# The stage between attention and experts in four interleaved blocks of 512 tokens, and its routing in four chunks

## What was changed

The middle stage becomes a pipeline over four blocks g of 512 tokens. The adapter of block g - 1, the last norm of block g - 2, the projection and the first norm of block g + 1 are placed between the matmuls of block g's feed-forward. The adapter of the last block and the logits of batch entry 0 follow; then come the last norm of block 3 and the logits of entry 1. Statistics and the application of the time norm are split into steps placed apart. The affine part of the second norm is folded into two passes. In the routing, running sums are formed in doubling steps over a padded tile, the two choices are handled in one operation, the search for each slot's expert is one comparison and one reduction, and the list is made in four chunks from float32r tiles with only the token number in them. The gate of a row no longer comes from the list: eight gates are stored behind each row of `h_rows`, come with the gather, and are picked by a product with the slot's expert and a sum.

```diff
             XT = early("XT", [P, DC, N])
             V = early("V", [P, NT, VROW])
+            with nc.sbuf_tensor("lane", [P, 2, NT, P], F32R) as lane:
+                pass
             MN = early("MN", [P, QT, S], BF16)
+            with nc.sbuf_tensor("pick", [P, 2, NT, NHALF], F32R) as pick:
+                pass
             with nc.sbuf_tensor("QF", [P, 16384], F32R) as QF:
                 pass
             arena_qk = early("arena_qk", [P, 16384])
...
+            def first_norm(g):
+                pe.wait_ge(EV["n1"], g + 1)
+                if g >= 2:
+                    pe.wait_ge(EV["he"], g - 1)
+                to_feature(g % 2, 2, NB).then_inc(EV["lt"], 1)
+
+            def last_norm(g):
+                pe.wait_ge(EV["n3"], g + 1)
+                if g >= 2:
+                    pe.wait_ge(EV["he"], g + 1)
+                to_feature(g % 2, 2, XB[g // 2]).then_inc(EV["ht"], 1)
+
...
+            first_norm(0)
+            for g in range(2 * B):
+                for f in range(FC):
+                    expand(g, f)
+                    if f == 2 and g >= 2:
+                        last_norm(g - 2)
+                    if f == 3 and g:
+                        down_in(g - 1)
+                    if f == 6 and g:
+                        down(g - 1)
+                pe.wait_ge(EV["g1"], FC * g + FC)
+                if g >= 2:
+                    pe.wait_ge(EV["nh"], g - 1)
+                contract(g, 0, range(FC))
+                if g:
+                    expert(g - 1)
+                contract(g, 1, range(3))
+                if g:
+                    up(g - 1)
+                contract(g, 1, range(3, FC))
+                if g and g < 2 * B - 1:
+                    project(g + 1)
+                contract(g, 2, range(FC))
+                contract(g, 3, range(2))
+                if g < 2 * B - 1:
+                    first_norm(g + 1)
+                contract(g, 3, range(2, FC)).then_inc(EV["f2"], 1)
 
...
-                logits(b)
-            last_norm(B - 1)
-            logits(B - 1)
+            last_norm(2)
+            down_in(3)
+            down(3)
+            expert(3)
+            up(3)
+            logits(0)
+            rows(range(0, 2))
+            last_norm(3)
+            rows(range(2, 4))
+            logits(1)
+            rows(range(4, 8))
 
             pe.wait_ge(oh_done, 1)
-            flat = oh[2].rearrange("p t e -> p (t e)")
+            flat = oh[:, 2, :, :].rearrange("p t e -> p (t e)")
             mm(ps[:, 1, 0:P], cst(C_TRI), flat, start=True, stop=True)
             mm(ps[:, 1, P:2 * P], ones, flat, start=True, stop=True).then_inc(cnt_mm, 1)
 
             for k in range(2):
-                pe.wait_ge(pick_done, k + 1)
                 for t in range(NT):
-                    last = mm(ps[:, 2, 0:2 * NHALF], lane[:, k, t, :], pick[:, k, t, :, :].rearrange("p w s -> p (w s)"),
-                              start=k + t == 0, stop=k == 1 and t == NT - 1)
+                    if t % (NT // 2) == 0:
+                        pe.wait_ge(pick_done, 2 * k + t // (NT // 2) + 1)
+                    last = mm(ps[:, 2, 0:NHALF], lane[:, k, t, :], pick[:, k, t, :], start=k + t == 0,
+                              stop=k == 1 and t == NT - 1)
             last.then_inc(list_mm, 1)
 
 
...
+            root(1, 0)
+            root(1, 1)
+            first_norm(0)
+            gelu(0, range(FC))
+            first_norm(1)
+            for g in range(1, 2 * B):
+                gelu(g, range(3))
+                if g >= 2:
+                    last_norm(g - 2)
+                gelu(g, range(3, 4))
+                down_in(g - 1)
+                gelu(g, range(4, FC))
+                adapter(g - 1)
+                root(2, g - 1)
+                if g < 2 * B - 1:
+                    root(1, g + 1)
+                    first_norm(g + 1)
+                else:
+                    time_root(0)
+                root(3, g - 1)
+            last_norm(2)
+            down_in(3)
+            adapter(3)
+            root(2, 3)
+            root(3, 3)
+            copy_rows(range(0, 2))
+            last_norm(3)
+            copy_rows(range(2, 4))
+            time_root(1)
             act.wait_ge(smx, 1)
             go(lg, pos, ACT.Exp).then_inc(sme, 1)
-            copy_rows(B - 1)
...
+            def head(g):
+
+                v.wait_ge(EV["wo"], g + 1)
+                link(tt(x_of(g), two_banks(g % 2, 0), row_bo, ALU.add))
+                statistics(1, g, x_of(g))
+                normed(1, g, NB[g % 2], x_of(g))
+
+            def plus_b2(g):
+                link(tt(x_of(g), x_of(g), row_b2, ALU.add))
+
+            def ffn_sum(g):
+                v.wait_ge(EV["f2"], g + 1)
+                tt(x_of(g), x_of(g), two_banks(g % 2, 2), ALU.add).then_inc(EV["x2"], 1)
+
+            def adapter_sum(g):
+                v.wait_ge(EV["up"], g + 1)
+                tt(x_of(g), x_of(g), two_banks(g % 2, 0), ALU.add).then_inc(EV["x3"], 1)
+                v.wait_ge(EV["x3"], g + 1)
+
+            def second_norm(g):
+
+                both = deviation(2, g)
+                for t, (mean, _) in enumerate(both):
+                    last = stt(out_of(g)[:, t, :], x_of(g)[:, t, :], mean, rows4[:, 3, :], ALU.subtract, ALU.mult)
+                link(last)
+                for t, (_, scale) in enumerate(both):
+                    last = stt(out_of(g)[:, t, :], out_of(g)[:, t, :], scale, rows4[:, 4, :], ALU.mult, ALU.add)
+                link(last)
+
+            def time_stats(g):
...
 
             head(0)
...
+            head(1)
+            plus_b2(0)
+            plus_b2(1)
+            ffn_sum(0)
+            for g in range(1, 2 * B + 1):
+                v.wait_ge(EV["xt"], g)
+                link(tt(x_of(g - 1), x_of(g - 1), row_up, ALU.add))
+                if g == 3:
+                    time_stats(0)
+                    time_stats(1)
+                    time_var(0)
+                if g == 4:
+                    time_norm(0)
+                adapter_sum(g - 1)
+                statistics(2, g - 1, x_of(g - 1))
+                second_norm(g - 1)
+                if g < 2 * B - 1:
+                    head(g + 1)
+                statistics(3, g - 1, out_of(g - 1))
+                normed(3, g - 1, x_of(g - 1), out_of(g - 1))
+                if g < 2 * B - 1:
+                    plus_b2(g + 1)
+                if g < 2 * B:
+                    ffn_sum(g)
+            time_stats(2)
+            time_stats(3)
+            time_var(1)
+            time_norm(1)
 
...
+            link(tt(oh[:, 0:2, :, :], cst(C_IOTA, NE).rearrange("p (a o e) -> p a o e", a=1, o=1).to_broadcast((P, 2, NT, NE)),
+                    pif.rearrange("p t (k o) -> p k t o", o=1).to_broadcast((P, 2, NT, NE)), ALU.is_equal))
+            tt(oh[:, 2, :, :], oh[:, 0, :, :], oh[:, 1, :, :], ALU.add).then_inc(oh_done, 1)
+
+            link(tt(prod, oh[:, 0:2, :, :], gate.rearrange("p k (t o) -> p k t o", o=1).to_broadcast((P, 2, NT, NE)), ALU.mult))
+            tt(w8, prod[:, 0, :, :], prod[:, 1, :, :], ALU.add).then_inc(w8_done, 1)
+
+            v.wait_ge(w8_done, 1)
             v.wait_ge(cnt_mm, 1)
-            link(cp(tot.rearrange("p t e -> p (t e)"), ps[:, 1, P:2 * P]))
-            link(v.memset(cum[:, 0, :], 0.0))
-            for t in range(NT):
-                link(tt(cum[:, t + 1, :], cum[:, t, :], tot[:, t, :], ALU.add))
-
-            link(ts(base[:, 0, :], cum[:, NT, :], float(SLOT - 1), 1.0 / SLOT, ALU.add, ALU.mult))
-            link(ts(base[:, 0, :], base[:, 0, :], -(SLOT - 1) / (2.0 * SLOT), None, ALU.add))
-            link(ts(base[:, 0, :], base[:, 0, :], MAGIC, None, ALU.add))
-            link(ts(base[:, 0, :], base[:, 0, :], -MAGIC, float(SLOT), ALU.add, ALU.mult))
-            link(v.memset(base[:, 1, 0:1], 0.0))
-            for e in range(NE):
-                link(tt(base[:, 2, e:e + 1], base[:, 1, e:e + 1], base[:, 0, e:e + 1], ALU.add))
-                if e < NE - 1:
-                    link(cp(base[:, 1, e + 1:e + 2], base[:, 2, e:e + 1]))
-            link(tt(pos.rearrange("p t e -> p (t e)"), ps[:, 1, 0:P], cum[:, 0:NT, :].rearrange("p t e -> p (t e)"), ALU.add))
-            link(tt(pos, pos, base[:, 1:2, :].to_broadcast((P, NT, NE)), ALU.add))
-            for k in range(2):
-                link(tt(prod, pos, oh[k], ALU.mult))
-                link(v.tensor_reduce(place[:, k, :], prod, AX.X, ALU.add))
+            pad = NT // 2
+            link(cp(run[0][:, pad:, :].rearrange("p t e -> p (t e)"), ps[:, 1, P:2 * P]))
+            for n in range(4):
+                src, dst = run[n % 2], run[1 - n % 2]
+                link(tt(dst[:, pad:, :], src[:, pad:, :], src[:, pad - 2 ** n:pad - 2 ** n + NT, :], ALU.add))
+            cum = run[0]
+            link(ts(rounded, cum[:, pad + NT - 1, :], 1.0 / SLOT, (SLOT - 1) / (2.0 * SLOT), ALU.mult, ALU.add))
+            link(ts(rounded, rounded, MAGIC, None, ALU.add))
+            low = NE // 2
```

(195 more changed lines are left out.)

205 lines of the change are left out of this document (40 added, 165 removed).

## The program it belongs to

```python
# x: (2, 1024, 256); everything float32
x = rotate_4_channels(x, theta, phi)
# transformer layer: 16 heads of 16, bias of (2, 16, 1024, 1024), one mask row per batch entry
h = ln(x) * (1 + scale) + shift
x = h + softmax(q @ k.T / 4 + bias, masked) @ v @ Wo + bo
h = ln(x) * g2 + beta2
x = x + gelu2(h @ W1 + b1) @ W2 + b2                  # 256 -> 1024 -> 256, gelu2(x) = x*sigmoid(1.702x)
# adapter of width 64, one expert matrix per batch entry
a = gelu(x @ down_W.T + down_b); a = a @ Wsel.T + bsel + emb
x = ln(a @ up_W.T + up_b + x) * ln_gamma + ln_beta
# mixture of experts: 8 experts 256 -> 1024 -> 256, two per token
h = ln(x) * ln_g + ln_b
h = (h - h.mean(tokens)) * rsqrt(h.var(tokens) + 1e-8) * gamma + beta   # the "time norm", per batch entry
gates, idx = top_2(softmax(h @ router_w)); gates = gates / gates.sum()
out = x + sum over 2 experts of gate * (relu(h @ w1 + b1) @ w2 + b2)
```

## Where the time went without the edit

| stage, by the chain of waits and the timeline | from us | to us | length us |
|---|---|---|---|
| attention | 0 | 649.8 | 649.8 |
| projection of batch entry 0 | 650.1 | 661.1 | 11.0 |
| first norm of it, transposes and scaling | 661.1 | 669.5 | 8.4 |
| feed-forward of batch entry 0 | 669.5 | 724.9 | 55.4 |
| adapter 0, projection 1, norms, first product of the feed-forward of entry 1 | 724.9 | 795.8 | 70.9 |
| second product of entry 1's feed-forward | 795.8 | 823.7 | 27.9 |
| adapter, norms, time norm and logits of entry 1 | 823.7 | 870.9 | 47.3 |
| routing, to the indices of the first gather | 870.9 | 914.2 | 43.3 |
| gathers, transposes, splitting of rows | 914.2 | 923.5 | 9.3 |
| experts | 923.5 | 1218.2 | 294.7 |

### One profiled run, no edit

The page is one execution under the profiler, slowest core; times in us unless marked ns, Lnnn a source line. Parts: engine busy times, 40 slices in busy tenths (PEclk is TensorE's granted clock), DMA queues, the critical chain, the costliest instruction groups (busy, mean ns, idle before and its releaser), DMA issues.

```text
span 1218.2 us, 27787 instructions
## 1 busy us (share of the span) xinstructions
PE 1088.3 (89%) x10267; PEld 864.0 (71%) x10392; DVE 710.3 (58%) x1345; ACT 774.5 (64%) x1433; POOL 618.7 (51%) x470
## 2 busy tenths in 40 slices
PE   3888999999999999989997998797546999999995
PEld 3545777777776777767776476385446999999995
DVE  6645655666565566556664015427575778787872
ACT  3436888888887888868883413413215787877872
POOL 3837777779988777667770000000004454545533
PEclk9989999999999999989999998897557999999998
DMA  8498877899878888877860000001254878778852
GB/s 265 136 409 286 249 250 249 266 324 323 267 262 302 304 277 254 285 255 250 250 191 1 1 1 1 0 1 35 92 201 131 240 207 248 222 231 232 226 144 26
DMA packets 105154, 240.43 MB, mean 197 GB/s; under 512 B 12768, under 2 KB 53728, under 8 KB 105056
## 3 DMA queue, kind: packets, MB, share of 16 engines
q1 hardware_dynamic: 93952, 222.50, 55.5%
q0 software_dynamic: 11104, 16.52, 6.7%
HBM read 218.02 MB, written 18.87 MB: 194 GB/s over the span
## 4 chain that ended last, share of the span: by engine, by line
PE 81%; DVE 7%; DMA 3%; issue 3%; POOL 3%; ACT 2%; SPq 0%; POOLq 0%; DVEq 0%; ACTq 0%
PE ps L951 21%; PE ps L763 20%; PE ps L707 10%; PE ps L696 7%; PE ps L874 5%; PE ps L862 4%; PE ps L689 4%; PE ps L670 2%; POOL arena_b L522 1%; PE ps L839 1%; PE ps L931 1%; PE ps L821 1%; DVE tail L1393 1%; DMA k_parts<-arena_b 1%; DVE arena_pt L1404 1%
## 5 line engine op out<-in xcount | busy, mean ns | idle before, releaser
L1352 DVE CUSTOM_DVE_ANT_0 arena_b<-ps,arena_b 128x1024 f32<-128x1024 f32 x256 | 304.0, 1222 | 161.5 <-PE ps L696 142.7
L1104 ACT ACTIVATE arena_pt<-ps 128x512 f32<-128x512 f32 x512 | 291.1, 594 | 97.7 <-PE ps L763 97.6
L763 PE MATMUL ps<-consts,arena_b 128*128 128x128 f32 x2048 | 285.5, 281 | 1.1 <-ACT arena_pt L1104 0.7
L522 POOL TENSOR_TENSOR arena_b<-arena_b,MN 128x1024 f32<-128x1024 f32 x128 | 274.2, 2142 | 15.5 <-DMA arena_b<-in_fside 13.4
L763 PEld LDWEIGHTS ps<-consts,arena_b 128*128 128x128 f32 x2048 | 219.5, 142 | 84.3 <-issue 73.5
L529 POOL TENSOR_SCALAR arena_b<-arena_b,rowmax 128x1024 f32<-128x1024 f32 x128 | 143.6, 1122 | 122.9 <-DVE rowmax L1352 122.4
L1088 ACT ACTIVATE arena_b<-arena_b,rowmax 128x512 f32<-128x512 f32 x256 | 183.4, 717 | 10.6 <-DVE rowmax L1352 10.6
L594 POOL DMA_INDIRECT out_rows<-ysb,ctxT x46 | 88.3, 1919 | 128.4 <-DVE ysb L1612 118.5
L707 PE MATMUL ps<-arena_pt,V 128*32 128x128 f32 x4096 | 139.0, 277 | 0.0
L707 PEld LDWEIGHTS ps<-arena_pt,V 128*32 128x32 f32 x4096 | 104.6, 110 | 46.2 <-issue 46.0
L579 POOL DMA_DIRECT2D out_rows<-arena_qk x1 | 0.8, 794 | 235.9 <-ACT arena_pt L1148 235.9
(11 more groups left out here) (235 smaller groups left out, 1752.0 us busy)
## 6 DMA issues: line engine op xcount, KB each, us to landing
arena_b<-in_fside SPq DMA_DIRECT2D x256, 512.0 KB, 4.7
arena_b<-in_e_w SPq DMA_DIRECT2D x46, 1024.0 KB, 5.6
q_parts<-arena_b SPq DMA_DIRECT2D x8, 512.0 KB, 6.7
k_parts<-arena_b SPq DMA_DIRECT2D x8, 512.0 KB, 8.8
QF<-q_parts SPq DMA_DIRECT2D x8, 512.0 KB, 7.1
QF<-k_parts SPq DMA_DIRECT2D x8, 512.0 KB, 10.6
QF<-q_parts SPq DMA_DIRECT2D x16, 256.0 KB, 5.3
QF<-k_parts SPq DMA_DIRECT2D x16, 256.0 KB, 5.4
```

Of the source, the lines that this page charges most:

```text
L522: tt(SC[:, j, :], SC[:, j, :], m.rearrange("p a k -> p (a k)"), ALU.add).then_inc(masked, 1)
L763: last = pe.transpose(ps[:, 4 + half, t * P:(t + 1) * P], SC[:, j, half * BLK + t * P:half * BLK + (t + 1) * P], ident)
L1104: go(PT[:, e, r, half * BLK:(half + 1) * BLK], ps[:, 4 + half, :], ACT.Exp, scale=-1.0).then_inc(exp_done, 1)
L1352: v.tensor_tensor_reduce(out=SC[:, j, :], in0=ps[:, 2 * (j % 2):2 * (j % 2) + 2, :].rearrange("p a k -> p (a k)"), in1=SC[:, j, :], scale= ...
```

## Measured

The edit saved 2.3% of the run time.

The kernel takes 1190.68 us (median of four runs, 1190.38 to 1192.37), against 1218.57 us for the kernel before (median of four, 1217.88 to 1219.93). The ratio is 0.9773 (95% interval 0.9756 to 0.979), 27.9 us less. The profiled execution spans 1188.8 us at a granted TensorE clock of 0.957 (0.944 before).

A forecast was written before the change was run, and what follows sets the result against it. It took the stretch from 650 to 923 us as bound in turn by TensorE and by serial VectorE norms TensorE waits for. 1218.3 - 18 (middle stage) - 15 (routing) = 1185 us, 8 times in 10 between 1176 and 1196.

The forecast's parts named there:

- 18 us from the middle stage: Middle stage: the last logits end near 853 us instead of 871, 18 us off.
- 15 us from the routing: Routing: running sums 4.5 us less, slot search and merged operations 2 us, list 8 us, together 15 us.
- The interleaving hides the adapter and keeps the clock: Middle stage: interleaved, VectorE needs about 18 us per block against TensorE's 38, so norms hide.
- the 6 us allowed: Middle stage up to the last feed-forward: 6 us of small stalls beside 156 us of TensorE work.
- One block behind the last adapter instead of two: Middle stage's tail: one block's norms instead of two take about 7 us off; first half's logits done before the last norm.
- 3 us to fill: Start of the middle stage: filling the pipeline costs 3 us on top of 156 us of TensorE work.
- The running sums: Routing: 880.1 to 887.6 us becomes about ten operations of 0.2 to 0.3 us, 4.5 us less.
- the list: Routing: 13.98 us of TensorE-bound matmuls halve columns, drop to float32r and overlap their making in four chunks; 8 us.
- the rest: Routing: slot search and the merged operations give 2 us.
- The experts stay as they are: Expert stage: unchanged; 0.35 us more VectorE work per slot, hidden under TensorE.

## Review

### Why the prediction was right, and where its terms were off

The forecast was 1185 us (1176 to 1196): 18 us from the middle stage and 15 us from the routing. The time was 1190.68 us, 27.9 us faster than before. **The main cause is in two halves that add up.** With the old middle stage and the new routing the kernel took 1206.4 us. So the four-block pipeline is worth 15.7 us of time (13.6 us in the traces, 220.8 to 207.2), and the routing with its gather 12.6 us (43.3 to 28.0 us for the routing itself, and 2.5 us given back behind it). Of the 13.6 us, 8.7 come from the shorter tail, with one block behind the last adapter instead of two, and 4.9 from the part before it.

**The interleaving hides the adapter and keeps the clock: right, and more rests on it than the forecast said.** It said that the norms and hand-overs of a block, about 18 us of VectorE against TensorE's 38, would vanish behind the products. In the trace after, VectorE is busy for 18.6 and 21.6 us of a block's 43 and TensorE for 41.4, and TensorE waits about 5 us for others inside the pipeline (four times 0.78 us for the last activation of a block, two times 1.0 us for a first norm), near the 6 us allowed. The granted clock is 1.00 from 670 to 820 us, where before it fell to 0.66 and 0.76 in windows of the same stage. With the adapter alone placed whole between two blocks, an order that the kernel before did not have either, the kernel took 1224.8 us, 34 us more. About 16 us of that are TensorE's waits, and about as much is the same matmuls running at the lower clock behind them: four products took 3.62 us instead of 1.93. The Trainium skill, "TensorE: Matmul & The Clock Gate", section "What's actually happening", says that "the default state is throttled, and activity releases the throttle", between 1.2 and 2.4 GHz; the trace agrees, since gaps of 0.8 to 1.7 us between short products in that run went with a granted clock of 0.73, and the pipeline's single gaps of 0.8 to 1.0 us between long runs of products with 1.00.

**One block behind the last adapter instead of two: right in sum, by errors that cancel.** From the end of the last feed-forward product to the last logits it is 38.6 us instead of 47.3, 8.7 us less, against about 9 forecast. The norms themselves, from the last adapter's sum to the last norm's output, went from 20.6 us for two blocks to 11.1 for one, 9.5 less where the forecast had 7. For the rest of its 9 it named only that the first half's logits are done before the last norm, and that gave nothing: before, TensorE already ran them at 836.7 to 843.6 us, while VectorE worked on the norms. And 0.9 us were lost ahead of the sum, 12.5 us from the last product instead of 11.6, with TensorE waiting 1.9 us for the norm of block 2 before it takes up the last adapter. The logits still run at half clock, 7.0 us, as forecast.

**The step that failed: "3 us to fill".** The forecast gave the stage, to the end of the last feed-forward product, 156 us of TensorE's work, 3 us to fill the pipeline and 6 us of stalls, 165 us, or 9 us less than before; it took 168.6 us, 4.9 less. The first product begins 5.1 us after the projection ends, of which TensorE idles 3.9, since ScalarE, in its fixed order, waits for the variance of block 1 before it scales block 0, whose transposes are done. With that one square root moved behind the scaling the first product began 13.6 us after the first projection matmul instead of 16.0, the clock did not dip (1.00 instead of 0.80 from 665 to 670 us), and the first layer took 14.0 us instead of 15.7. The middle stage fell by 4.1 us, to 203.1, and the kernel took 1187.3 us. So the term cost 3.9 us of waiting and, what the forecast had at nothing, 1.7 us of slower products behind it: 5.6 us instead of 3. In three other kernels with the same fill the slower products cost 2.9 to 3.1 us. Of the 3.6 us by which the 165 us were exceeded, the rest is TensorE's work, 157.9 us at full clock instead of 156, less 0.9 us of stalls. With the square root moved the wait is 1.5 us and the clock costs nothing, so the 3 us could have been had.

**Routing 15 us: the sizes were right, one of the reasons was not.** The running sums took 2.85 us instead of 7.5 (4.6 saved, 4.5 forecast), the list 10.7 us from its first VectorE operation instead of 19.1 (8.4 saved, 8 forecast), the rest 2.3 (2 forecast). Of the list's reasons one was idle on TensorE: halving the columns did nothing to the products. With float32 tiles of 46 columns 32 products took 13.9 us, as they had with 92 columns, and the kernel 1196.2 us, in one run; the list took 16.2 us, so 5.5 of the 8.4 hang on the type and 2.9 on the chunks and the smaller VectorE operations. The float32r type made eight of them 1.92 us instead of 3.5, which turned the list from TensorE's bound to VectorE's.

**The experts stay as they are: wrong at their entry by 2.5 us.** From the index of the first gather to the first expert product it took 11.7 us instead of 9.3. GpSimd's first indirect issue took 3.12 us instead of 1.07, because a subtraction of two SBUF tiles on VectorE, 2.29 us long, was moved beside it. With the subtraction moved away the issue took 1.07 us and the hand-over 8.9 us, with the weight loads still running beside it; the kernel took 1188.3 us in one run. In all five kernels that had the subtraction beside the issue, the issue took 3.12 us. The Trainium skill, "SBUF — State Buffer", section "SBUF: two separate sides", says that VectorE and GpSimd share a port pair under "an exclusive lock, not a bandwidth split", also for a VectorE operation with two SBUF inputs against a GpSimd operation that reads SBUF; the trace agrees, as the subtraction had begun 0.11 us before the issue and the issue ended 0.94 us after the subtraction did. Where an issue had begun first, 0.46 us ahead of the moved subtraction, neither was longer (0.95 and 2.28 us). Past that point the stage did stay as it was, 294.5 us against 294.7.

The sum as measured: 4.9 + 8.7 + 15.3 - 2.5 = 26.4 us, and the medians differ by 27.9. The attention stage, whose code is the same in every kernel, ended between 645.8 and 649.0 us in the six traces with the new tiles and at 650.1 in the one trace before. That scatter is wider than the difference; it stays open whether the new layout, or anything else of the change, has a part in it.

### What to carry to other kernels

Price a gap of TensorE twice: as a wait, and as the matmuls behind it at the lower clock. Where the adapter stood whole between blocks the two were about equal, 16.3 us and some 17, and an interleaving that looked like 6 us per block was worth 34 within the pipeline. When a pipeline over blocks is written, read its fill apart: one operation of the second block ahead of the first block's on an engine with a fixed order cost 3 to 4 us. When a term is said to come from work that is "already done", look in the trace before whether it was done there as well. And before a VectorE operation is moved, look at what GpSimd does in its new place.

### What the runs showed of the hardware that was not expected

- Matmuls with a 128 x 128 stationary tile took, at half clock, 437 ns for 92 and 434 ns for 46 float32 columns (13.98 and 13.89 us for 32), and 240 ns for 46 float32r columns (1.92 us for eight). Between these two widths the moving columns did not set the price of float32 products; the type did.
- An indirect DMA issue of GpSimd (1.07 us alone) took 3.12 us beside a VectorE subtraction of two SBUF tiles that had begun just before it, in five kernels out of five, and 1.07 us beside weight loads, with 303 GB/s of DMA in the window.
- Gaps of 0.8 to 1.7 us between short products went with a granted clock of 0.73 in their window and 0.87 in the next, and the 14 us of dense products behind them took 2.2 us longer, and 2.5 to 3 us longer where one more gap of 3.2 us went before. One gap of 3.9 us ahead of the same products did as much: four traces have 1.7 to 3.1 us more, though the kernel is the same up to that point.
